# Causal attention layer on eight cores: the first head group's maxima from unsplit fp32 projections, and the maximum's rows spread together with the queries

## The chip, the cores and the metric

One Trainium2 chip, eight cores, one program on all of them. Each core computes a quarter of the queries of one of two sequences. The metric is the device time of the slowest core in microseconds; the execution behind the profile took 72.11 us around a span of 70.6 us from the first to the last instruction of its slowest core.

## The reference, cut to what matters

```python
xn = layernorm(x)                                   # x: 2 x 1024 x 128
Q, K, V = heads(xn @ WQ), heads(xn @ WK), heads(xn @ WV)      # 16 heads of 8
score = einsum('bhqd,bhkd->bhqk', Q, K) / sqrt(8) + causal_mask
score = exp(score - max(score, axis=-1))
score = score / sum(score, axis=-1)
out = einsum('bhqk,bhkd->bhqd', score, V).reshape(B, S, E) @ WO
x = x + out + (fp8(xn) @ fp8(kernel)).astype(bf16) + bias
```

## The kernel before

**Work of a core.** 256 of the 1024 queries (every fourth), all 1024 keys, 16 heads in four groups of four heads (`NG = 4`, `J = 4`), two heads to a "pair". The keys are ordered in eight tiles of 128, the queries in eight strips of 32, so that strip s needs the key tiles 0 to s.

**Start.** x comes in two halves of 512 rows ("lots"), is normalised by VectorE and ScalarE, turned by TensorE (PE), and multiplied by WK (banks 4 and 5 of PSUM, one per lot) and WQ (bank 6). These products are fp32. Each result is then cut into three bf16 parts: copy to bf16, take it off in PSUM with a product by `minus_eye`, copy the rest, and so on (`take_off_keys`, `take_off_queries` on PE; `cut_queries`, `cut_keys` on VectorE; the first lot's keys on ScalarE). A "fill" spreads the parts of one pair over the 128 rows with the 0/1 matrices `select`, in such a way that one bf16 product of 128 rows sums six terms of part times part. Fills of keys (`K`, group, lot) go to `kr` through ScalarE (`take_keys`), fills of queries (`Q`, group) to `qs`. Keys of the groups 2 and 3 are put into `kr` by twelve DMAs on SP instead.

**Maxima.** For each group nine "A" banks (`A_BANKS`, `max_scores`) hold all scores of the four heads, 32 queries by up to 512 keys for each, in the four strips of 32 rows of a bank; a mask is added by products of `consts`. Each product has all 128 rows: its queries come from `qz`, a copy of `qs` in which the other head's 64 rows are zero. For the first group `qz` is written by VectorE and ScalarE, for the others by two DMAs each on SP, behind the twelve of the keys. VectorE reduces each bank (`take_max`, L621 and L618) and joins the halves (`join_max`, L626); GpSimd cuts the negated maximum into three bf16 parts (`split_max`); PE turns them into rows ("turn", `turn_max`, L816, in a bank of the same ring of three); ScalarE copies the rows of three partitions into `qs` (L519, `write_max`), where they meet rows of ones in `kr`, so that the score products subtract the maximum.

**Scores and values.** Each group has five "scores" steps (L842, masks L848): keys by queries, 64-row tiles, two heads at once, into a slot of two banks; ScalarE exponentiates the slot (L503); "values" (L863) multiply by V in fp32 in tiles of 32 columns, two steps behind. When a group is done its sums and products are copied (L495), turned (L826) and divided. Slots form a ring of two (`S_RING`), shared by fills and scores; the A banks, turns and the dense product share a ring of three (`A_RING`).

**What sets the order.** Every engine walks the same list `PLAN`, made by `plan()` from tables such as `FILL_AFTER`, `STEP_AFTER` and `TURN_AFTER`: after which A bank the next fill, step or turn stands. In each engine's queue the instructions run in that order. PE also runs dummy products of zeros (`keep_warm`, L669): 18 at the start and 11 between take-offs and fills.

Of the kernel before, what the change touches and what calls it, by code (L numbers as in the profile page):

```python
# [63 lines left out]
WARM = [18, 3, 2, 0, 0, 6]  # L64
# [3 lines left out]


EYE, MASK, FOLD, ONES = slice(0, 128), slice(128, 256), slice(256, 288), slice(288, 289)  # L70
NCONST = 290
# [17 lines left out]
FIRST_FILLS = [("K", 0, 0), ("Q", 0)]  # L89
FILL_AFTER = {0: ('K', 0, 1), 2: ('K', 1, 0), 4: ('Q', 1), 6: ('K', 1, 1), 7: ('Q', 2), 17: ('Q', 3)}  # L90
V_AFTER = 14
STEP_AFTER = [13, 15, 16, 18, 23, 25, 28, 28, 28, 30, 32, 33, 35, 37, 37, 37, 39, 41, 41, 41]
TURN_AFTER = [11, 20, 30, 37]
DENSE_AFTER = 33

# [30 lines left out]
def plan():  # L126

    ops = [("fill", fill) for fill in FIRST_FILLS]
    turned, steps, total, banks = 0, 0, NG * NSTEP, NG * NA
    m = 0  # L130
    while m < banks or steps < total:
        if m < banks:
            ops.append(("A", m // NA, m % NA))
        if m == V_AFTER:
            ops.append(("V", 1))
        if m in FILL_AFTER:
            ops.append(("fill", FILL_AFTER[m]))
        while turned < NG and m >= TURN_AFTER[turned]:
            ops.append(("turn", turned))
            turned += 1  # L140
        while steps < total and m >= STEP_AFTER[steps]:
            values = [("values", steps - PV_LAG)] if steps >= PV_LAG else []
            g, k = divmod(steps - PV_LAG, NSTEP)
            ops += values + [("scores", steps)] if k == NSTEP - 1 else [("scores", steps)] + values
            if k == 0 and g > 0:
                ops.append(("turn out", g - 1))
            steps += 1
        if m == DENSE_AFTER:
            ops.append(("dense", 0))
        m += 1  # L150
    for n in range(total - PV_LAG, total):
        ops.append(("values", n))
    return ops + [("turn out", NG - 1)]
# [4 lines left out]
UNITS = [op for op in PLAN if op[0] in ("A", "turn", "dense", "turn out")]  # L158
UNIT_AT = {unit: u for u, unit in enumerate(UNITS)}
FREED = [sum(unit[0] != "turn" for unit in UNITS[:u + 1]) for u in range(len(UNITS))]  # L160
SLOTS = [op for op in PLAN if op[0] in ("fill", "scores")]
SLOT_AT = {op: s for s, op in enumerate(SLOTS)}


def layer_kernel(nc, xk, xq, wq, wk, wv, wo, wf, s_in, s_k, bias, consts_in, out):
    ctx = ExitStack()
    with ctx:
# [8 lines left out]
        ones_rows = sb("ones_rows", [128, 1], fp32)  # L176
# [16 lines left out]
        q_parts = sb("q_parts", [128, NP, SQ], bf16)  # L193
        kr = sb("kr", [128, PAIRS, S], bf16)
        qs = sb("qs", [128, PAIRS, SQ], bf16)
        qz = sb("qz", [128, 2, PAIRS, SQ], bf16)
        vr = sb("vr", [128, KT, H * VC + VW - VC], fp32)
        probs = sb("probs", [128, P_RING, 2 * C], fp32)
        half_max = sb("half_max", [128, NG, 2, NS], fp32)
# [33 lines left out]
        K_BANKS, Q_BANK = [A_BANK, A_BANK + 1], A_BANK + 2  # L233
# [11 lines left out]
        qz_zero = sem("qz_zero")  # L245
        half_set = sem("half_set")
# [22 lines left out]
        first_k_taken = sem("first_k_taken")  # L269
        first_q_taken = sem("first_q_taken")  # L270
# [3 lines left out]
        max_left = sem("max_left")  # L274
        max_ready = sem("max_ready")
        max_rows = [sem(f"max_rows{h}") for h in range(2)]
        v_ready = sem("v_ready")
        v_copied = sem("v_copied")
        queries_padded = [sem(f"queries_padded{g}") for g in range(NG)]
# [32 lines left out]
        def write_max(g, h, copy, bank):  # L312
            rows = slice(HALF * h, HALF * h + NP)
            return copy(group_queries(qs, g)[rows].rearrange("p a (s r) -> p a s r", s=NS),
                        bank[rows, :].rearrange("p (s a r) -> p a s r", s=NS, a=2))

        def queries_slot(g):
            return ps_slots[:, SLOT_AT["fill", ("Q", g)] % S_RING, :, 0:SQ]

        @block.sync  # L320
        def _(sp):
# [19 lines left out]
            sp.wait_ge(qz_zero, 1)  # L341
            for op in PLAN:
                if op[0] == "fill" and op[1][0] == "Q" and op[1][1] > 0:

                    g = op[1][1]
                    sp.wait_ge(slot_taken, SLOT_AT[op] + 1)
                    for h in range(2):
# [8 lines left out]
        def _(pool):  # L356
# [6 lines left out]
            pool.tensor_copy(ones_rows[:], consts[:, ONES]).then_inc(eye_cast, 1)  # L363
# [43 lines left out]
            def split_max(g):  # L407

                pool.wait_ge(max_joined, g + 1)
                pool.tensor_copy(max_parts[:, g, :, 0], neg_max[:, g, :])  # L410
                pool.drain()
                pool.tensor_tensor(max_rest[:, g, :], neg_max[:, g, :], max_parts[:, g, :, 0], ALU.subtract)
                pool.tensor_tensor(max_parts[:, g, :, 1], neg_max[:, g, :], max_parts[:, g, :, 0], ALU.subtract)
                pool.drain()
                pool.tensor_tensor(max_parts[:, g, :, 2], max_rest[:, g, :], max_parts[:, g, :, 1], ALU.subtract).then_inc(max_ready, 1)  # L415
# [551 lines left out]
```

## Time and profile before

| | before |
|---|---|
| median of three runs | 71.49 us (71.02 to 72.26) |
| profiled execution | 72.11 us, span 70.6 us |
| spans of the eight cores | 68.0 to 70.6 us |
| PE busy | 57.7 us (82%), 960 products |
| VectorE (DVE) busy | 41.1 us (58%) |
| ScalarE (ACT) busy | 39.0 us (55%) |
| GpSimd (POOL) busy | 27.4 us (39%) |
| HBM traffic | 1.06 MB read, 0.13 MB written |

All times of a trace count from the first instruction of its core. A product's end in the trace is modelled, so that successive products overlap; what one costs in a stream is read from start to start. PEclk is the clock that was granted to TensorE: 1.00 is 2.4 GHz, 0.50 is 1.2 GHz.

### The profile page before, as it was taken

The numbers are of one execution on the slowest core, as the hardware profiler recorded it, in microseconds if no ns is written. First come the engines' busy times: TensorE is split into PE (matmuls) and PEld (weight loads), VectorE is DVE, ScalarE is ACT, GpSimd is POOL, SyncE is SP. The second block draws the span as 40 slices with busy tenths as digits, with TensorE's granted clock in tenths as the row PEclk, the third lists the DMA queues.
The fourth block names the chain that finished last, engine by engine and source line by source line (L and its number), as shares of the span: only waits on it lengthen the run. The fifth ranks groups of instructions, "written<-read, shape, count | busy, mean of one in ns | idle before, by whom it ended". The sixth has DMA issues, their size and how long they took to land.

```text
span 70.6 us, 2608 instructions; the slowest of 8 cores (68.0 to 70.6 us)
## 1 busy us (share of the span) xinstructions
PE 57.7 (82%) x960; PEld 31.9 (45%) x961; DVE 41.1 (58%) x107; ACT 39.0 (55%) x57; POOL 27.4 (39%) x67
## 2 busy tenths in 40 slices
PE   0999399989889954799999769999999299995350
PEld 0334164725223522329565237757574156552330
DVE  2839886169759985863347887886869330040230
ACT  0251598063639570542397543799897198992200
POOL 5999803778630003878601877240000700000000
PEclk9999999999999999755589999999999999999855
DMA  0596340001223243000000300000000000000002
GB/s 0 161 136 146 56 101 0 0 5 55 94 84 109 77 105 80 15 0 5 0 0 9 73 2 9 0 0 9 0 9 0 0 0 9 0 0 9 5 0 74
DMA packets 3100, 2.53 MB, mean 36 GB/s; under 512 B 912, under 2 KB 2448, under 8 KB 3088
## 3 DMA queue, kind: packets, MB, share of 16 engines
q1 hardware_dynamic: 2512, 2.10, 12.1%
q10 hardware_dynamic: 576, 0.27, 2.1%
q8 instruction: 8, 0.13, 0.8%
q14 instruction: 4, 0.03, 0.2%
HBM read 1.06 MB, written 0.13 MB: 17 GB/s over the span
## 4 chain that ended last, share of the span: by engine, by line
PE 61%; DVE 12%; issue 9%; DMA 6%; ACT 4%; POOLq 2%; POOL 2%; DVEq 0%; ACTq 0%
PE ps L863 13%; PE ps L801 12%; PE ps L842 8%; DMA xs<-xk 6%; PE ps L731 5%; DVE half_max L621 4%; PE ps L746 4%; PE ps L686 3%; PE ps L680 3%; PE ps L806 3%; DVE stats L539 2%; PE ps L816 2%; PE ps L906 2%; PE ps L735 2%; ACT qs L519 2%
## 5 line engine op out<-in xcount | busy, mean ns | idle before, releaser
L621 DVE TENSOR_REDUCE half_max<-ps 128x1 f32<-128x512 f32 (+2 forms) x40 | 21.7, 580 | 8.6 <-PE ps L806 5.0
L503 ACT ACTIVATE probs<-ps 128x1024 f32<-128x1024 f32 (+1 forms) x20 | 18.2, 938 | 4.9 <-PE ps L848 4.5
L801 PE MATMUL ps<-kr,qz 128*32 128x512 bf16 (+3 forms) x192 | 13.9, 354 | 2.3 <-DMA qz<-qs 1.4
L863 PE MATMUL ps<-probs,vr 128*32 128x256 f32 (+7 forms) x256 | 11.5, 292 | 0.1
L669 PE MATMUL ps<-idle 128*128 128x512 bf16 x29 | 8.6, 449 | 1.6 <-DVE idle L529 1.6
L410 POOL CAST max_parts<-neg_max 128x8 bf16<-128x8 f32 x4 | 0.8, 199 | 20.3 <-DVE neg_max L626 20.3
L801 PEld LDWEIGHTS ps<-kr,qz 128*32 128x32 bf16 x192 | 4.8, 96 | 7.9 <-issue 6.9
L842 PE MATMUL ps<-qs,kr 64*128 64x256 bf16 (+7 forms) x128 | 7.9, 233 | 0.3
L519 ACT ACTIVATE qs<-ps 3x512 bf16<-3x512 f32 x7 | 4.1, 588 | 5.5 <-PE ps L816 5.4
L471 ACT ACTIVATE kr<-ps,ones_rows 128x1024 bf16<-128x1024 f32 (+1 forms) x4 | 4.0, 1008 | 3.4 <-PE ps L731 3.4
L806 PE MATMUL ps<-consts 128*32 128x128 bf16 x128 | 5.8, 236 | 0.0
L669 PEld LDWEIGHTS ps<-idle 128*128 128x128 bf16 x29 | 3.2, 112 | 5.7 <-issue 3.8
L863 PEld LDWEIGHTS ps<-probs,vr 128*32 128x32 f32 x256 | 4.8, 109 | 1.6 <-issue 0.4
L842 PEld LDWEIGHTS ps<-qs,kr 64*128 64x128 bf16 x128 | 3.3, 95 | 4.5 <-issue 4.2
L646 DVE RECIPROCAL sums_inverse<-ps 128x8 f32<-128x8 f32 x4 | 0.8, 208 | 7.3 <-PE ps L826 7.2
L848 PE MATMUL ps<-consts 64*128 64x64 bf16 x64 | 4.4, 195 | 0.0
L806 PEld LDWEIGHTS ps<-consts 128*32 128x32 bf16 x128 | 3.6, 104 | 0.7 <-issue 0.2
L731 PE MATMUL ps<-k_parts,select 32*128 32x512 bf16 x24 | 3.3, 375 | 0.5 <-ACT k_parts L466 0.3
L816 PE MATMUL ps<-consts,max_parts 128*3 128x64 bf16 x64 | 1.6, 192 | 2.4 <-POOL max_parts L415 2.4
L358 POOL MEMSET kr<- 128x4096 bf16 x1 | 3.5, 3517 | 0.0
L746 PEld LDWEIGHTS ps<-w_sb,xnT 128*128 128x128 f32 x16 | 2.8, 260 | 1.0 <-issue 1.0
L848 PEld LDWEIGHTS ps<-consts 64*128 64x128 bf16 x64 | 3.2, 99 | 0.1
(92 smaller groups left out, 80.4 us busy)
## 6 DMA issues: line engine op xcount, KB each, us to landing
kr<-k_parts SPq DMA_DIRECT2D x12, 64.0 KB
xs<-xk SPq DMA_DIRECT2D x2, 256.0 KB, 4.3
qz<-qs SPq DMA_DIRECT2D x6, 64.0 KB, 2.0
x_own<-xq SPq DMA_DIRECT2D x1, 128.0 KB, 6.5
out<-y SPq DMA_DIRECT2D x1, 128.0 KB, 1.8
consts<-consts_in ACTq DMA_DIRECT2D x1, 72.5 KB, 4.1
w_sb<-wk ACTq DMA_DIRECT2D x1, 64.0 KB, 4.9
w_sb<-wq ACTq DMA_DIRECT2D x1, 64.0 KB, 7.2
```

The lines of the kernel that those rows point to most:

```text
L471: return act.activation(kr[:, 2 * g:2 * g + 2, lot_keys(n)][:, banks, :], slot, ACT.Identity, bias=ones_rows[:, 0:1])
L503: act.activation(probs[:, n % P_RING, :].rearrange("p (b c) -> p b c", b=2)[:, :, 0:used], ps_slots[:, s % S_RING, :, 0:used], ACT.Exp, sc ...
L519: write_max(op[1], h, lambda to, bank: act.activation(to, bank, ACT.Copy), ps_a[:, u % A_RING, :]).then_inc(max_rows[h], 1)
L621: last = dve.tensor_reduce(flat[:, at:at + 1], bank[:, col:col + 128 * tiles], AX.X, ALU.max, negate=True)
L669: pe.matmul(ps[:, bank, :], idle[:, 0:128], idle[:], start=True, stop=True)
L731: last = pe.matmul(ps_slots[:, s % S_RING, a, :], select[rows, 0, pair // groups, part, :], k_parts[rows, part, lot_keys(n)], start=part = ...
L746: last = pe.matmul(ps[:, OUT_BANK, i * 128:(i + 1) * 128], xnT[:, t * 128:(t + 1) * 128], w_sb[:, 2, :], start=True, stop=True)
L801: last = pe.matmul(bank[STRIP * n:STRIP * (n + 1), col:col + tiles * 128], qz[:, h, pair, STRIP * s:STRIP * (s + 1)], tile_keys(pair, firs ...
L806: last = pe.matmul(bank[STRIP * n:STRIP * (n + 1), col:col + 128], consts[:, FOLD], consts[:, MASK], start=False, stop=col == masked[-1], ...
L842: pe.matmul(banks[:, h, at:at + width(t)], tile_keys(2 * g + a, t)[rows], qs[rows, 2 * g + a, STRIP * t:SQ], start=(at == 0), stop=False, ...
L848: last = pe.matmul(banks[:, h, col:col + 2 * width(t)].rearrange("p (a q) -> p a q", a=2)[:, :, 0:STRIP], consts[rows, MASK], fold[rows], ...
L863: last = pe.matmul(ps_out[32 * j:32 * j + 32, STRIP * t:SQ], vr[:, t, VC * (J * g + j):VC * (J * g + j) + VW], probs[:, n % P_RING, at:at ...
```

## The change

Four things are changed.

1. **First group in fp32.** `k_first` (64 rows, 1024 keys) and `q_first` (64 rows, two heads' copies of 256 queries, the other head's rows zero by a factor from `marks`) are copied from the projections as they stand, before they are cut. The first group's A banks multiply these in fp32, in tiles of 32 rows by 32 columns: strips 0 and 1 of a bank from one row group, strips 2 and 3 from the other. `SWAPPED` exchanges the two row groups in every second bank. For the groups 1 to 3 the products read `qs` and `kr` in tiles of 64 rows by 32 columns, exchanged in the same way. `qz`, its memsets and its six DMAs are gone.
2. **Maximum's rows.** "turn" is gone. A new fill `M` of each group spreads the queries a second time and adds the maximum's rows into the same banks (32 products, L727); ScalarE, in two groups together with VectorE, copies the slot into `qm`, which the scores read.
3. **Banks and cuts.** The key projections use banks 0 and 1, the query projection bank 7; the first half's values are projected later. ScalarE makes all key cuts; VectorE makes the last two query cuts between the first group's reduces (`Q_CUTS`).
4. **Order.** `PLAN` is read from a list of words: A a maximum bank, k0/k1/q a take-off, K, Q and M fills, V values' projection, S scores, P values, T a group's turn, D the dense product. The dummy products after the first 18 are gone.

```diff
-WARM = [18, 3, 2, 0, 0, 6]
+WARM = 18
 A_BANKS = [
     [(0, 7, 0, 4)], [(0, 6, 0, 4)], [(0, 5, 0, 4)], [(0, 4, 0, 4)], [(0, 3, 0, 4)],
-    [(0, 7, 4, 4)], [(0, 6, 4, 3), (384, 0, 0, 1)], [(0, 1, 0, 2), (256, 5, 4, 2)], [(0, 4, 4, 1), (128, 2, 0, 3)],
+    [(0, 6, 4, 3), (384, 0, 0, 1)], [(0, 7, 4, 4)], [(0, 4, 4, 1), (128, 2, 0, 3)], [(0, 1, 0, 2), (256, 5, 4, 2)],
 ]
+SWAPPED = {s: i % 2 for i, bank in enumerate(A_BANKS) for _, s, _, _ in bank}
-STEP_AFTER = [13, 15, 16, 18, 23, 25, 28, 28, 28, 30, 32, 33, 35, 37, 37, 37, 39, 41, 41, 41]
+ORDER = """
+A A k1 k0 q A k0 A A K00 k1 q A K10 A A Q1 A K01 A A A K11 V A A Q3 M0 A A Q2 S A A S V A A S S P A
...
-            sp.wait_ge(qz_zero, 1)
...
-                        sp.dma_start(group_queries(qz[:, h, :, :], g)[half_rows(h)], group_queries(qs, g)[half_rows(h)]
-                                     ).then_inc(queries_padded[g], 16)
...
+            def first_keys(n):
+                act.wait_ge(k_projected[n], 1)
+                act.activation(k_first[:, lot_keys(n)], ps[0:HALF, K_BANKS[n], :], ACT.Copy).then_inc(k_first_ready, 1)
...
+            first_keys(0)
+            cut_keys(0, 0)
+            first_keys(1)
+            cut_keys(1, 0)
+            cut_keys(0, 1)
+            cut_keys(1, 1)
+            cut_keys(0, 2)
+            cut_keys(1, 2)
...
+            for h in range(2):
+                last = dve.tensor_scalar(q_first[:, h, :], ps[0:HALF, Q_BANK, 0:SQ], marks[0:HALF, 1 + h:2 + h], None, ALU.mult)
+            last.then_inc(q_first_ready, 1)
...
+            def fill_queries_and_max(g):
...
+                spread(banks, 1, g, q_parts, False)
+                pe.wait_ge(max_ready, g + 1)
+                for s in range(NS):
+                    for a in range(2):
+                        for h in range(2):
+                            y, x = (a, h) if g == 0 else (h, a)
+                            at = HALF * (y ^ SWAPPED[s]) + STRIP * x
+                            last = pe.matmul(banks[HALF * h:HALF * h + NP, a, STRIP * s:STRIP * (s + 1)], max_parts[:, g, s, :],
+                                             consts[:, at:at + STRIP], start=False, stop=(s == NS - 1), skip_group_check=True)
...
                 for m, (col, s, first, tiles) in enumerate(pieces):
+                    queries, keys = slice(STRIP * s, STRIP * (s + 1)), slice(128 * first, 128 * (first + tiles))
                     for n in range(J):
-                        h, pair = n // 2, 2 * g + n % 2
-                        last = pe.matmul(bank[STRIP * n:STRIP * (n + 1), col:col + tiles * 128],
-                                         qz[:, h, pair, STRIP * s:STRIP * (s + 1)], tile_keys(pair, first, tiles),
-                                         start=(m == 0), stop=not masked and m == len(pieces) - 1, skip_group_check=True)
+                        y, x = divmod(n ^ 2 * SWAPPED[s], 2)
+                        if g == 0:
+
+                            rows = slice(GROUP * y, GROUP * (y + 1))
+                            operands = (q_first[rows, x, queries], k_first[rows, keys])
+                        else:
+                            rows = half_rows(y)
+                            operands = (qs[rows, 2 * g + x, queries], kr[rows, 2 * g + x, keys])
+                        last = pe.matmul(bank[STRIP * n:STRIP * (n + 1), col:col + tiles * 128], *operands, start=(m == 0),
+                                         stop=not masked and m == len(pieces) - 1, skip_group_check=True)
```

How the instructions move. On PE, behind the three projections, before the change (`minus_eye` marks take-offs, `select` fills, `idle` dummies, `qz` the maximum banks, `w_sb` as the first name the values' projection):

```order
L686 MATMUL ps<-xnT,w_sb 128x512
L746 MATMUL ps<-w_sb,xnT 128x128 x4
L697 MATMUL ps<-k_parts,minus_eye 128x512
L702 MATMUL ps<-q_parts,minus_eye 128x256
L669 MATMUL ps<-idle 128x512 x3
L697 MATMUL ps<-k_parts,minus_eye 128x512
L669 MATMUL ps<-idle 128x512 x2
L702 MATMUL ps<-q_parts,minus_eye 128x256
L697 MATMUL ps<-k_parts,minus_eye 128x512
L731 MATMUL ps<-k_parts,select 128x512 x6
L735 MATMUL ps<-q_parts,select 128x256 x6
L697 MATMUL ps<-k_parts,minus_eye 128x512
```

The same place of the changed kernel:

```order
L651 MATMUL ps<-xnT,w_sb 128x512
L782 MATMUL ps<-k_first,q_first 32x512 x8
L662 MATMUL ps<-k_parts,minus_eye 128x512 x2
L667 MATMUL ps<-q_parts,minus_eye 128x256
L782 MATMUL ps<-k_first,q_first 32x512 x4
L662 MATMUL ps<-k_parts,minus_eye 128x512
L782 MATMUL ps<-k_first,q_first 32x512 x8
L788 MATMUL ps<-consts 32x128 x4
L695 MATMUL ps<-k_parts,select 128x512 x6
L662 MATMUL ps<-k_parts,minus_eye 128x512
L667 MATMUL ps<-q_parts,minus_eye 128x256
```

Five of the nine maximum banks of the first group now stand ahead of the first fill; before, all nine stood behind the fills of the first keys and queries.

On PE around the first group's maximum rows, before (L801 are maximum banks of the second group, L816 the turn, L842 the first scores):

```order
L801 MATMUL ps<-kr,qz 32x512 x12
L816 MATMUL ps<-consts,max_parts 3x64 x16
L801 MATMUL ps<-kr,qz 32x512 x8
L806 MATMUL ps<-consts 32x128 x4
L842 MATMUL ps<-qs,kr 128x256 x4
```

And in the changed kernel (L782 with `kr,qs` are maximum banks of the second group, L695 fills, L727 the maximum's products, L815 the first scores):

```order
L695 MATMUL ps<-k_parts,select 128x512 x6
L782 MATMUL ps<-kr,qs 32x512 x12
L695 MATMUL ps<-k_parts,select 128x512 x6
L739 MATMUL ps<-w_sb,xnT 128x128 x4
L782 MATMUL ps<-kr,qs 32x512 x8
L788 MATMUL ps<-consts 32x128 x4
L695 MATMUL ps<-q_parts,select 128x256 x12
L727 MATMUL ps<-consts,max_parts 3x32 x32
```

Two key fills, the values' projection, five maximum banks and two query spreads now stand between the first group's last maximum bank and its maximum rows, where three maximum banks stood.

## Rows read from the trace of the kernel before

**Rows 1.** The list of cores: span, and mean clock granted to TensorE.
```profile
core 0: 70.6 us, clock 0.923
core 1: 68.4 us, clock 0.974
```

**Rows 2.** The page's strips, 40 slices of 1.76 us, in tenths.
```profile
PE   0999399989889954799999769999999299995350
PEclk9999999999999999755589999999999999999855
```

**Rows 3.** Stretches: length, busy PE, PEld, DVE, ACT, POOL; clock; last row L669 alone.
```profile
12.86:64.22 51.36, 45.55 (x920) 26.00 (x920) 31.75 (x67) 32.23 (x43) 18.93 (x43) 0.93 0.09 26
28.00:36.00 8.00, 7.24 (x100) 4.32 (x102) 4.30 (x8) 3.49 (x5) 5.66 (x8) 0.57 0.04 10
...
12.86:64.22 51.36, 2.86 (x11) 1.07 (x11) 0.93 0.09 26
```

**Rows 4.** The chain that ended last: start us, length us, what.
```profile
12.00 0.86 PE ps L686 x2
...
18.22 0.68 DVE k_parts L595
...
19.04 0.40 PE ps L801 x4
...
26.67 0.18 DVE neg_max L626
...
28.53 0.40 PE ps L816 x16
...
53.74 0.76 DVE half_max L621 x2
...
54.59 0.18 DVE neg_max L626
...
56.10 0.40 PE ps L816 x16
...
62.74 1.45 PE ps L863 x40
```

**Rows 5.** PE's waits, 12.86 to 64.22: us in total, times, longest; one row.
```profile
PE ps L801 <- DMA qz<-qs: 1.4, 1, 1.4
```

**Rows 6.** Groups by shape, 36 to 64.22 us: busy us, mean ns of one.
```profile
L801 PE MATMUL ps<-kr,qz 128*32 128x512 bf16 x48 | 4.2, 382 | 0.6 <-ACT qs L519 0.4 <-DVE half_max L621 0.2
...
L863 PE MATMUL ps<-probs,vr 128*32 128x256 f32 x32 | 2.6, 390 | 0.1
...
L863 PE MATMUL ps<-probs,vr 128*32 128x32 f32 x32 | 1.1, 207 | 0.0
...
L801 PE MATMUL ps<-kr,qz 128*32 128x128 bf16 x20 | 1.2, 219 | 0.0
```

**Rows 7.** Timeline of PE: start us, length us, what.
```profile
16.66 0.51 PE L735 MATMUL ps<-q_parts,select 32*128 32x256 bf16 x6
17.10 0.39 PE L697 MATMUL ps<-k_parts,minus_eye 128*128 128x512 bf16 x1
...
43.22 0.29 PE L806 MATMUL ps<-consts 128*32 128x128 bf16 x8
43.45 0.39 PE L842 MATMUL ps<-qs,kr 64*128 64x256 bf16 x4
...
43.80 0.65 PE L863 MATMUL ps<-probs,vr 128*32 128x96 f32 x16
...
48.44 0.41 PE L816 MATMUL ps<-consts,max_parts 128*3 128x64 bf16 x16
48.78 0.29 PE L842 MATMUL ps<-qs,kr 64*128 64x128 bf16 x4
```

**Rows 8.** Timelines of VectorE, and of SP's queue.
```profile
12.11 0.42 DVE L588 CAST q_parts<-ps 128x256 bf16<-128x256 f32 x1 [0.52 <-PE ps L692]
...
15.28 8.92 SPq L339 DMA_DIRECT2D kr<-k_parts  x12
```

More of the change, by code:

```diff
@@ L126, in plan @@
 def plan():
[L128 to L153, printed above, removed]
+    ops, done = [], {}
+    for word in ORDER.split():
+        n = done[word] = done.get(word, -1) + 1
+        if word == "A":
+            ops.append(("A", *divmod(n, NA)))
+        elif word[0] in "KQM":
+            ops.append(("fill", (word[0], *map(int, word[1:]))))
+        elif word[0] == "k":
+            ops.append(("off K", int(word[1]), n))
+        else:
+            ops.append(({"S": "scores", "P": "values", "T": "turn out", "V": "V", "D": "dense", "q": "off Q", "w": "warm"}[word], n))
+    return ops
 PLAN = plan()
-UNITS = [op for op in PLAN if op[0] in ("A", "turn", "dense", "turn out")]
+UNITS = [op for op in PLAN if op[0] in ("A", "dense", "turn out")]
 UNIT_AT = {unit: u for u, unit in enumerate(UNITS)}
-FREED = [sum(unit[0] != "turn" for unit in UNITS[:u + 1]) for u in range(len(UNITS))]
 SLOTS = [op for op in PLAN if op[0] in ("fill", "scores")]
 SLOT_AT = {op: s for s, op in enumerate(SLOTS)}
+SHARED = [("fill", ("K", 0, 0)), ("fill", ("M", 0)), ("fill", ("M", NG - 1))]
 def layer_kernel(nc, xk, xq, wq, wk, wv, wo, wf, s_in, s_k, bias, consts_in, out):
@@ L310, in group_queries, with slot_banks @@
             return tile[:, 2 * g:2 * g + 2, :]
[L312 to L318, printed above, removed]
+        def slot_banks(s):
+            return ps_slots[:, (s + 1) % S_RING, :, :]
         @block.sync
@@ L665, in _, with multiply_zeros @@
         def _(pe):
-            def keep_warm(times, bank):
-                for _ in range(times):
-                    pe.matmul(ps[:, bank, :], idle[:, 0:128], idle[:], start=True, stop=True)
+            def multiply_zeros(bank):
+                pe.matmul(bank, idle[:, 0:128], idle[:], start=True, stop=True)
             pe.wait_ge(idle_set, 1)
-            keep_warm(WARM[0], OUT_BANK)
+            for _ in range(WARM):
+                multiply_zeros(ps[:, OUT_BANK, :])
             def turn_x(n):
@@ new lines, in spread, with fill_keys @@
+                        last = pe.matmul(banks[:, a, 0:moving.shape[1]], select[rows, side, pair // groups, part, :], moving,
+                                         start=(part == 0), stop=last_one and part == NP - 1, skip_group_check=True)
+                return last
+            def fill_keys(g, n):
+                s = SLOT_AT["fill", ("K", g, n)]
+                wait_slot(s)
+                pe.wait_ge(select_set, 2)
+                pe.wait_ge(k_cut[n], NP)
+                spread(slot_banks(s), 0, g, k_parts[:, :, lot_keys(n)], True).then_inc(slot_filled, 1)
@@ L810, in turn_max @@
-            def turn_max(g):
-                u = UNIT_AT["turn", g]
-                wait_bank(u)
-                pe.wait_ge(max_ready, g + 1)
-                for s in range(NS):
-                    for h in range(2):
-                        last = pe.matmul(ps_a[HALF * h:HALF * h + NP, u % A_RING, HALF * s:HALF * (s + 1)],
-                                         max_parts[:, g, s, :], consts[:, half_rows(h)], start=(s == 0), stop=(s == NS - 1),
-                                         skip_group_check=True)
@@ L832, in scores @@
                 if step == 0:
-                    for h in range(2):
-                        pe.wait_ge(max_rows[h], g + 1)
+                    wait_taken(("M", g))
+                    if 2 * g < NEAR:
+                        for n in range(2):
+                            wait_taken(("K", g, n))
                 wait_slot(s)
-                banks = ps_slots[:, s % S_RING, :, :]
+                banks = slot_banks(s)
                 for col, t in step_pieces(step):
@@ L928, in core_constants @@
     p = np.arange(128)
-    c[:, EYE] = np.eye(128)
     r = np.arange(STRIP)
     after = np.array(key_order(share))[None, :] > SHARE * r[:, None] + share
+    c[:, EYE] = np.eye(128)
+    for n in range(NGROUP):
+        c[GROUP * n + r, MASK] = np.where(after, MASKED / 2, 0)
     for h in range(2):
-        c[HALF * h + r, MASK] = np.where(after, MASKED / 2, 0)
         c[HALF * h:HALF * h + NP, ONES] = 1
+        c[:, HEADS.start + h] = p % GROUP // DK == h
     c[:, FOLD] = p[:, None] % GROUP == np.arange(GROUP)
```

318 lines of the change are left out of this document (148 added, 170 removed).

## The prediction, made before the changed kernel was run

> **What bounds the kernel now.** I read four views. First the list of cores [rows 1]: the slowest core has the lowest mean clock, 0.923, and the core with the highest, 0.974, is 2.2 us shorter, so TensorE's clock is in the time. Then the strips of the page [rows 2]: PE is busy in nearly every slice, with thin slices near 26 to 28 us and 53 to 56 us, and its granted clock is low just behind the first of them, from about 28 to 36 us. Third the stretches [rows 3]: between the end of the projections (12.86) and the end of the last product (64.22) PE is busy 45.55 of 51.36 us, while VectorE and ScalarE are busy 31.75 and 32.23. Last the chain of work [rows 4] and PE's waits [rows 5]: the first maximum product waits for the third key cut and starts at 19.04; the first group's maxima are joined at 26.85 but their rows are turned at 28.53; the last group's are joined at 54.77 and turned at 56.10, with PE nearly empty meanwhile; and the second group's maxima wait 1.4 us for the padded copy of their queries, a DMA queued on SP behind twelve key DMAs whose issues take 8.92 us [rows 8].
>
> So PE is the bound, but with holes. I therefore make a ledger of PE from 12.86 to 64.22; what follows it (the last turn, the output product, the store) is the same code and keeps its length.
>
> The ledger before, 51.36 us:
> idle, 51.36 - 45.55 = 5.8 [rows 3];
> slow clock, 7.24 us busy at a mean of 0.57 in 28 to 36, so 7.24 x 0.43 = 3.1 [rows 3];
> eleven dummy products, 11 x 0.21 = 2.3 (2.86 with their ends) [rows 3];
> tails: a 128-column product is shown for 219 ns but streams for about 55, so each stop of PE hides some 0.16 us in "busy" [rows 6]; I estimate 20 stops from the thin slices and gaps, 3.2;
> the rest, 51.36 - 5.8 - 3.1 - 2.3 - 3.2 = 37.0, is work.
>
> **The prices.** bf16: (382 - 219) ns for 384 more columns is 0.42 ns a column, so a 512-column bank costs 0.22 with its four strips side by side [rows 6]. fp32: (390 - 207) for 224 columns is 0.82 ns for each of the two passes, so 1.63 ns a column and 0.84 a bank, also with four strips side by side [rows 6]. A change of tile shape: eight mask products from 43.22 should end streaming at 43.33, and the products of another shape start at 43.45; I take 0.1 a change [rows 7].
>
> **The change part by part.**
> (a) First group in fp32, straight from the projections. Nine banks at 0.84 instead of 0.22: +5.6. Two neighbouring banks use opposite row groups, so the second may stream beside the first. In the new order banks (0,1), (3,4) and (6,7) are neighbours; in the last pair the first bank ends in masks on its own tiles, which stand ahead of the second. I count two pairs at 0.75 each: +4.1 in sum; bounds +3.3 (three pairs) and +5.6 (none). No row of before shows 32x32 tiles or eight at once; the nearest is the pair of 64-row tiles of the scores, four of which, 256 wide, take 0.35 with their two masks where one after the other they would take 0.43 alone [rows 7]. That is why I take the pairs as real.
> (b) Other three groups, 64x32 instead of 128x32 tiles. Five neighbour pairs have an unmasked first bank, 5 x 0.16, and some masks overlap: -1.1; bounds 0 and -2.0 (all twelve pairs).
> (c) Maximum's rows spread with the queries. The old turns (four times 16 small products) go, and so does the copy of 3x512 numbers behind them; now each group's queries are spread a second time, into the tile that the scores use. Four such spreads more and one query spread less (the first group has no bf16 queries of its own): 3 x 0.44 = +1.3 (a query fill takes from 16.66 to 17.10 [rows 7]). The 16 small products take 0.34 (from 48.44 to 48.78 [rows 7]); 32 of half the width take between 0.34 and 0.68, I take 0.55: +0.8. Together +2.1; bounds +1.3 and +2.7.
> The Trainium skill, page "TensorE: Matmul & The Clock Gate", section "Wait — 56ns, not 53.3ns?", states that starts are never closer than about 25 ns; by it 32 products would cost 0.8, an estimate, and the sum would be 1.0 us longer. Eight masks of the trace start within 0.29 - 0.22 = 0.07 us, 10 ns apart, and speak against so high a floor here [rows 7].
> (d) Shapes. Counted over the order, PE changes tile shape 59 times before and 73 times after (values and maxima no longer share one): +1.4; bounds 0 and +2.5.
> (e) The eleven dummies go; their 2.3 us are not in the 37.0. The values of the first half only move. Their place was in the shadow of the cuts; now the fp32 banks stand there.
> (f) The padded queries and their six DMAs go: the 1.4 us wait goes. The twelve key DMAs stay, and start when the second lot's first cut is there, about 14.2 (12.86 and two copies of 0.6 on ScalarE, with their hand-overs); their 8.92 us of issues end near 23. The third group is the first to need them; of the 43.5 us of work below, 10.8 are done by 23.8, and the other 32.7 hold the maxima of three groups, so it starts near 31. Hidden; if it were not, PE would stand for what is missing.
> (g) VectorE and ScalarE. ScalarE takes all six key cuts (0.6 each) and two fp32 copies, and loses seven row copies and a padding copy; VectorE loses three key cuts, a padding and a row copy, and gains two fp32 query copies at some 0.42 [rows 8] and two half copies. Both stay near 32 us of work against more than 43 on PE: no term.
>
> Work after: 37.0 + 4.1 - 1.1 + 2.1 + 1.4 = 43.5.
>
> **Waits after.** The 5.8 idle and 3.2 of tails are 9.0 before. The first group: a bank can start when two query copies are done, 12.0 + 2 x 0.42 = 12.9, right behind the projections, instead of 19.04. Up to its last bank PE then has 7.6 - 1.5 + 0.4 (banks, masks) + 1.1 (take-offs) + 1.5 + 0.4 (two key fills, one query fill) + 1.3 (shapes) = 10.8: 23.8, and the join comes near 24.8 instead of 26.85. Behind it PE has 4.3 us of other work (two key fills, five banks, the first half's values, two query spreads) before it needs the split, which took 1.7 [rows 4]; between the last maximum bank and the last group's rows it has seven steps and a spread, about 3, against the last reduce, join and split, 56.10 - 53.74 = 2.4 [rows 4]. So both large holes close. Ring waits and the last copy stay; I take 2.5, bounds 1.5 and 6. The clock fell behind the thin slices, and with these closed I take it as full.
>
> PE's end: 12.86 + 43.5 + 2.5 = 58.9, against 64.22: -5.3. The profiled execution took 72.11 us around its span of 70.6, so 66.8; the median of the runs, 71.49, is 0.6 below it, so **66.2 us**, and a span near 65.3.
>
> **Rivals.**
> 1. The tiles don't run side by side across banks: +1.5 and +1.1 back, 68.8. For it: nothing in the trace shows eight at once. Against: 64-row and 32-column tiles each do. Chance 0.15.
> 2. The clock falls elsewhere, since PE's tiles are smaller and the dummies gone: 3.1 us as before, 69.3. For it: no core's mean clock is near 1, the best is 0.974 [rows 1]. Against: here it fell behind a hole, and not in the dense 36 to 51 us [rows 2]. Chance 0.16.
> 3. The change doesn't do what it says: the maxima don't come earlier for PE's sake, since one bank waits for the reduce three banks before and the copies crowd ScalarE; waits of 6 instead of 2.5: 69.7. Chance 0.10.
> 4. Better packing: three fp32 pairs, the low end of (c), waits of 1.5: -0.8 - 0.8 - 1.0, 63.6, or lower. Chance 0.15.
> 5. Slower than before: each maximum bank is now written by two row groups of the array at once, which no row of before shows (the scores' halves write two banks). If the halves of a bank go one after the other, each bank costs double: 9 x 0.84 + 27 x 0.22 = 13.5, and the pairs' 2.6 are lost, 82; it decides from 6.7 us on, two fifths of that. Chance 0.05.
> The Trainium skill, page "TensorEngine Tiling (Array Packing)", section "Gotcha 1: PSUM Pressure", states that different row tiles cannot access one PSUM bank at the same time; that is rival 5.
>
> **How the numbers follow.** The forecast's own case (64.5 to 68) has the remaining 0.39. The range 63.0 to 70.0 leaves out rival 5, a quarter of rivals 2 and 3 and a part of rival 4, under 0.2. Two per cent is about what a measurement can tell: faster means below 70.1, slower above 72.9. Faster 0.87, same 0.08, slower 0.05.
>
> **What would show it.** First maximum bank started at about 13.0 (19.04 before); first join near 24.8, last near 49 (58.9 less the 9.4 from join to end before [rows 4]); two fp32 banks of a pair starting within 0.1 us of each other (rival 1: 0.84 apart; rival 5: 1.7 for one bank); no low clock between 13 and 59 (rival 2); PE idle under 2 us between these (rival 3); PE's last product near 58.9. If the first group's banks take over 13 us together, (a) was wrong.

## The result, and the profile after

| | before | after |
|---|---|---|
| median on one chip, four runs each | 71.88 us (71.02 to 73.47) | **66.28 us** (65.99 to 66.37) |
| profiled execution | 72.11 us, span 70.6 us | 66.32 us, span 64.7 us |
| PE busy | 57.7 us (82%), 960 products | 55.3 us (85%), 1080 products |
| VectorE busy | 41.1 us | 37.4 us |
| ScalarE busy | 39.0 us | 38.5 us |

The ratio is 0.930, 95% interval 0.922 to 0.937. The forecast was 66.2 us with a span near 65.3. In some executions the cores of one die show a lower clock and the time is some per cent longer; ratios are formed without these, while medians and ranges hold every execution.

The list of cores of the changed kernel (span, mean clock granted to TensorE), answering to [rows 1]:

```profile
core 5: 64.7 us, clock 0.990
```

The strips of its page, 40 slices of 1.62 us, answering to [rows 2]:

```profile
PE   0999679989999899997999969899999889995330
...
PEclk9999999999999999999999999999999999999995
```

The stretch from the projections to PE's last product, and 28 to 36 us (length; busy PE, PEld, DVE, ACT, POOL; clock), answering to [rows 3]:

```profile
12.86:58.79 45.93, 43.64 (x1040) 24.83 (x1040) 29.51 (x66) 31.27 (x42) 18.88 (x43) 1.00 0.07 21
```
```profile
28.00:36.00 8.00, 7.67 (x250) 5.09 (x246) 6.46 (x14) 6.24 (x9) 6.63 (x12) 1.00 0.02 5
```

Three things are to be seen. The low clock from 28 to 36 us is gone: the mean there is 1.00, where it was 0.57. The thin slices near 26 to 28 and 53 to 56 us are gone as well. And PE's last product ends at 58.79 instead of 64.22; what stands behind it is the same code, and takes 5.9 us to the end of the span instead of 6.4. That difference is the output product: on the slowest core of before it ran at a clock of 0.50, and now at 1.00 (before, then after):

```profile
66.78 1.20 PE L906 MATMUL ps<-wo_sb,attT 128*128 128x128 f32 x4 [0.40 <-ACT attT L525]
```
```profile
61.38 0.68 PE L894 MATMUL ps<-wo_sb,attT 128*128 128x128 f32 x4 [0.39 <-ACT attT L490]
```

PE's timeline at the start (start us, length us, what; in brackets the idle time before and what ended it):

```profile
13.19 1.29 PE L782 MATMUL ps<-k_first,q_first 32*32 32x512 f32 x16 [0.37 <-DVE q_first L549]
14.41 0.61 PE L662 MATMUL ps<-k_parts,minus_eye 128*128 128x512 bf16 x2
...
15.06 1.06 PE L782 MATMUL ps<-k_first,q_first 32*32 32x512 f32 x8
16.05 0.39 PE L662 MATMUL ps<-k_parts,minus_eye 128*128 128x512 bf16 x1
...
23.66 0.82 PE L695 MATMUL ps<-k_parts,select 32*128 32x512 bf16 x6
...
27.25 0.66 PE L695 MATMUL ps<-q_parts,select 32*128 32x256 bf16 x12
27.84 0.56 PE L727 MATMUL ps<-consts,max_parts 128*3 128x32 bf16 x32
28.32 0.53 PE L782 MATMUL ps<-kr,qs 64*32 64x384 bf16 x12
...
32.09 0.41 PE L782 MATMUL ps<-kr,qs 64*32 64x512 bf16 x8
32.43 0.40 PE L815 MATMUL ps<-qm,kr 64*128 64x64 bf16 x8
```

(An fp32 product counts twice here, so a bank of four strips is x8, and the pair is the first row.) The maxima start at 13.19 instead of 19.04, right behind VectorE's two query copies. From start to start a pair costs 14.41 - 13.19 = 1.22 us and a bank alone 16.05 - 15.06 = 0.99, each with the change of shape behind it. The join on VectorE, first and last group:

```profile
24.64 0.17 DVE L584 TENSOR_TENSOR neg_max<-part_max 128x8 f32<-128x8 f32 x1
```
```profile
48.69 0.17 DVE L584 TENSOR_TENSOR neg_max<-part_max 128x8 f32<-128x8 f32 x1
```

What is left of PE's waits in the stretch is short (engine and line, what ended the wait: us, times, longest); the 1.4 us for `qz` [rows 5] is not among them:

```profile
PE ps L782 <- issue: 0.5, 1, 0.5
PE ps L782 <- DVE q_first L549: 0.4, 1, 0.4
...
PE ps L815 <- ACT probs L476: 0.3, 1, 0.3
```

### The profile page after: what moved, and what is told of

Same layout as the page of the kernel before. It is cut to its first block, busy times and chain, and to the rows that moved or that the text cites. A ratio compares the mean times of both kernels' runs of the same rounds, so it can differ in the third digit from the quotient of the medians.

```text
span 64.7 us, 2852 instructions; the slowest of 8 cores (62.8 to 64.7 us)
## 1 busy us (share of the span) xinstructions
PE 55.3 (85%) x1080; PEld 30.0 (46%) x1080; DVE 37.4 (58%) x104; ACT 38.5 (60%) x57; POOL 27.5 (42%) x67
## 4 chain that ended last, share of the span: by engine, by line
PE 72%; DMA 7%; issue 6%; DVE 5%; ACT 3%; SPq 1%; DVEq 0%; ACTq 0%
PE ps L782 18%; PE ps L836 15%; PE ps L695 9%; PE ps L815 8%; DMA xs<-xk 7%; PE ps L739 3%; PE ps L727 3%; PE ps L788 3%; PE ps L645 3%; PE ps L797 2%; PE ps L662 2%; PE ps L651 2%; ACT probs L476 2%; DVE stats L501 1%; PE ps L821 1%
## 5 line engine op out<-in xcount | busy, mean ns | idle before, releaser
L579 DVE TENSOR_REDUCE part_max<-ps 128x1 f32<-128x512 f32 (+2 forms) x40 | 21.3, 579 | 7.8 <-PE ps L782 4.6
L815 PE MATMUL ps<-qm,kr 64*128 64x256 bf16 (+7 forms) x128 | 7.2, 224 | 0.7 <-issue 0.3
L782 PE MATMUL ps<-kr,qs 64*32 64x512 bf16 (+3 forms) x144 | 7.3, 330 | 0.5 <-issue 0.5
L633 PE MATMUL ps<-idle 128*128 128x512 bf16 x18 | 5.9, 498 | 1.6 <-DVE idle L494 1.6
L782 PE MATMUL ps<-k_first,q_first 32*32 32x512 f32 (+3 forms) x96 | 6.8, 489 | 0.4 <-DVE q_first L549 0.4
L460 ACT ACTIVATE kr<-ps,marks 128x1024 bf16<-128x1024 f32 (+1 forms) x4 | 4.0, 1008 | 2.3 <-PE ps L695 2.3
L436 ACT ACTIVATE k_parts<-ps 128x512 bf16<-128x512 f32 x6 | 3.4, 591 | 3.1 <-PE ps L662 3.1
L815 PEld LDWEIGHTS ps<-qm,kr 64*128 64x128 bf16 x128 | 3.2, 94 | 4.4 <-issue 4.1
L788 PE MATMUL ps<-consts 64*32 64x128 bf16 (+1 forms) x128 | 4.5, 216 | 0.0
L782 PEld LDWEIGHTS ps<-kr,qs 64*32 64x32 bf16 x144 | 2.6, 90 | 2.9 <-issue 1.9
L788 PEld LDWEIGHTS ps<-consts 64*32 64x32 bf16 (+1 forms) x128 | 3.2, 93 | 0.9 <-issue 0.5
L782 PEld LDWEIGHTS ps<-k_first,q_first 32*32 32x32 f32 x96 | 2.0, 103 | 3.3 <-issue 3.1
```

The lines of the kernel that those rows point to most:

```text
L436: act.activation(k_parts[:, part, lot_keys(n)], ps[:, K_BANKS[n], :], ACT.Copy).then_inc(k_cut[n], 1)
L460: last = act.activation(kr[:, 2 * g:2 * g + 2, lot_keys(op[1][2])][:, pairs, :], slot[:, pairs, :], ACT.Identity, bias=marks[:, 0:1])
L579: last = dve.tensor_reduce(flat[:, at:at + 1], bank[:, col:col + 128 * tiles], AX.X, ALU.max, negate=True)
L633: pe.matmul(bank, idle[:, 0:128], idle[:], start=True, stop=True)
L782: last = pe.matmul(bank[STRIP * n:STRIP * (n + 1), col:col + tiles * 128], *operands, start=(m == 0), stop=not masked and m == len(pieces) ...
L788: last = pe.matmul(bank[STRIP * n:STRIP * (n + 1), col:col + 128], consts[rows, FOLD], consts[rows, MASK], start=False, stop=col == masked ...
```

## The experiments

The theory: (T1) holes closed, with the low clock behind them; (T2) the two row groups side by side; (T3) against these, fp32, second spreads and changes of shape as extra work on PE. The runs stand in three batches, in which the kernel before took 72.04 (1, 2, 4, 6), 72.43 (3, 5, 7, 9) and 71.74 us (8, 10, 11, 12) as a median; it scatters more than the changed kernels do. Across batches I therefore give differences of medians or spans, and the ratio beside them.

**1. No exchange of row groups.** Every bank takes the same row group for the same strips.

```diff
-SWAPPED = {s: i % 2 for i, bank in enumerate(A_BANKS) for _, s, _, _ in bank}
+SWAPPED = {s: 0 for i, bank in enumerate(A_BANKS) for _, s, _, _ in bank}
```

and the mask products likewise.

> The changed kernel, but the two row groups are not exchanged in every second bank, so neighbouring banks use the same tiles. If neighbouring banks really stream side by side and PE is the bound: the two fp32 pairs (1.5 us) and the five bf16 pairs with their masks (1.1 us) come back, 66.3 + 2.6 = 68.9. If the other engines set the pace of the maxima, or the banks never ran side by side: 66.3, within 0.4.

Measured: 68.69 us (68.36 to 69.26), ratio 0.958 (0.944 to 0.972), span 66.7. PE's timeline:

```profile
13.05 1.92 PE L782 MATMUL ps<-k_first,q_first 32*32 32x512 f32 x16 [0.37 <-DVE q_first L549]
14.90 0.60 PE L662 MATMUL ps<-k_parts,minus_eye 128*128 128x512 bf16 x2
```

The pair takes 14.90 - 13.05 = 1.85 instead of 1.22: side by side across banks is real and saves 0.63 a pair. The whole edit costs 2.0 us of span and 2.4 of median, against 2.6 in the forecast (1.5 and 1.1). Rival 1 falls. Each bank here is written by two row groups too, and costs (1.85 - 0.1) / 2 = 0.88, hardly more than the 0.84 of four strips from one, where rival 5 wanted the double: rival 5 falls.

The first group's stretch, and the one from there to PE's last product (length, busy PE, and so on as above), first in this run and then in the changed kernel:

```profile
13.05:25.37 12.32, 12.32 (x152) 4.29 (x153) 7.17 (x14) 5.37 (x9) 5.25 (x12) 1.00 0.20 66
25.37:60.80 35.43, 34.81 (x894) 21.20 (x888) 22.25 (x51) 25.50 (x33) 13.34 (x30) 1.00 0.02 4
```
```profile
13.19:23.66 10.47, 10.28 (x152) 4.09 (x154) 6.86 (x14) 5.38 (x9) 5.26 (x12) 1.00 0.21 72
23.66:58.79 35.13, 33.36 (x894) 20.71 (x888) 22.32 (x51) 25.62 (x33) 13.35 (x30) 1.00 0.02 6
```

With the exchange PE is busy 2.04 us less in the first group. That is three pairs' worth and not two: the pair whose first bank ends in masks gains as well. In the later groups PE is busy 1.45 less, but it also stands more there (1.77 us idle instead of 0.62), so that only 0.30 of it reaches the end.

**2. The first group's maxima from bf16.** The copies are rounded, so the first group's maxima are slightly off, which the softmax divides out; all else stands.

```diff
-            k_first = sb("k_first", [HALF, S], fp32)
+            k_first = sb("k_first", [HALF, S], bf16)
```

and `q_first` likewise.

> The changed kernel with k_first and q_first rounded to bf16 (the first group's maxima are then only near the true ones, which the softmax divides out again). If PE is the bound there: the 4.1 us that fp32 costs come back less what the cuts on ScalarE hold up, so between 62.2 and 64.5. If the first group's stage is set by the cuts and VectorE's reduces: 66.3, within 0.4.

Measured: 69.55 us (69.20 to 70.67); the profiled execution took 69.20, 2.9 **more** than the changed kernel's median. Neither expectation held. The strips, and the stretch 20 to 28 us:

```profile
PE   0999799769899999998999999897999999983500
...
PEclk9999999997555555579999999999999999999855
```
```profile
20.00:28.00 8.00, 8.00 (x80) 2.90 (x77) 4.79 (x11) 3.55 (x4) 2.50 (x6) 0.50 0.13 44
```

A bank now streams in a quarter of the time, and PE waits for ScalarE's key cuts (PE's waits, 12.86 to 40 us):

```profile
PE ps L662 <- ACT k_parts L436: 0.7, 2, 0.4
```

The strips are thin at 12 to 15 us, and behind that the clock stands at 0.50 from about 16 to 30. All eight cores show a low stretch, with means of 0.87 to 0.91.

**3. The same, with nine dummies among the first group's banks.** An order with nine more words `w`, each one dummy product of 512 columns.

```diff
-A A k1 k0 q A k0 A A K00 k1 q A K10 ...
+A A w w k1 k0 q A w w k0 A w A w K00 w k1 w q A w K10 ...
```

> The bf16 first group (69.6 us with a low clock from about 17 to 28 us) with nine dummy products between its take-offs, fills and first banks, 1.9 us in all. If the fp32 products' worth is that they keep TensorE's clock up: the clock stays at 1.00 and the time comes to 66.3 or below, since the low stretch goes; if the four-row-group bf16 banks are slow for another reason: 69.6 plus up to 1.9.

Measured: 65.03, 67.24, 64.99 and 68.25 us; ratio 0.897 (0.889 to 0.906), formed from the first and the third. In the profiled execution (65.03) the clock is full; the strip, and the first join:

```profile
PEclk9999999999999999999999999999999999999997
```
```profile
23.10 0.17 DVE L584 TENSOR_TENSOR neg_max<-part_max 128x8 f32<-128x8 f32 x1
```

So in experiment 2 it was the clock: the same banks with 9 x 0.21 = 1.9 us more to do are 4.2 us faster (65.0 against 69.20). Beside the two best executions fp32 costs 1.3 us (66.28 - 65.0; 2.3 by the ratios); the join, at 23.10 instead of 24.64, says 1.5. Gross, fp32 adds nine banks at some 0.65 less the pairs, about 4 (an estimate); about half of that stands where bf16 needs dummies or waits for cuts. Nor is the bf16 kernel always that fast: in its other two executions one or two cores had a mean clock of 0.935 to 0.951, and the median of all four, 66.14, is no better than 66.28. Why the clock fell on those cores was not settled.

**4 and 5. Only the clock, in the kernel before.** Eight dummies ahead of the first turn, and then seven ahead of the wait for `qz`.

```diff
+                        if g == 1:
+                            for _ in range(7):
+                                pe.matmul(bank, idle[:, 0:128], idle[:], start=True, stop=True)
                         pe.wait_ge(queries_padded[g], 32)
```

> The kernel before, with eight dummy products (1.7 us) on PE while it waits for the first group's maxima, just ahead of the first turn. If the low clock from 28 to 36 us follows from this hole: the granted clock there is 1.00 and the kernel gains up to 3.1 us less some 0.3 for dummies that end late, 71.5 to 69.0. If the clock falls whatever PE does: no change, or 0.3 slower.

> The kernel before, with seven dummy products (1.5 us) on PE ahead of the wait for the second group's padded queries, where the trace of before shows PE stopped from 25.5 to 27.1. The eight dummies of the run before stood 3 us later, behind that stop, and the clock had already fallen. If the low clock follows from this first stop: clock 1.00 from 28 to 36 us, and 2 to 3 us faster than before, 72.0 to 69.5. If it falls whatever PE does: no change.

Measured, eight ahead of the turn: 73.38 us (72.56 to 73.89), ratio 1.011 (0.992 to 1.031), unclear. In its trace PE had already stood for 2.01 us for `qz`, and the dummies themselves ran at the low clock:

```profile
27.61 1.47 PE L801 MATMUL ps<-kr,qz 128*32 128x512 bf16 x12 [2.01 <-DMA qz<-qs]
29.56 3.19 PE L815 MATMUL ps<-idle 128*128 128x512 bf16 x7 [0.48 <-DVE half_max L621]
```

They stood behind the stop that they should have filled. Seven ahead of the wait: 71.82 us (70.28 to 72.51), ratio 0.976 (0.959 to 0.993), a gain, but not surely one of 2%:

```profile
26.45 1.46 PE L795 MATMUL ps<-idle 128*128 128x512 bf16 x6 [0.16 <-issue]
27.83 0.83 PE L804 MATMUL ps<-kr,qz 128*32 128x512 bf16 x12
```
```profile
28.00:36.00 8.00, 6.67 (x148) 4.16 (x140) 5.49 (x10) 4.66 (x6) 6.11 (x11) 1.00 0.08 19
```

The clock from 28 to 36 is 1.00 instead of 0.57 [rows 3]. So the low clock of the kernel before followed the stop ahead of the second group. (The twelve bank products start 0.8 later than before, 27.83 instead of 27.07, but this core's projections had ended 0.6 later too, at 13.47; the dummies held the products up by 0.2.) What the low clock cost can be read where PE does the same work, from the first turn to the first values. Those values, and the stretch (length, busy PE, and so on), before and here:

```profile
36.28 0.64 PE L863 MATMUL ps<-probs,vr 128*32 128x256 f32 x8
```
```profile
28.53:36.28 7.75, 7.52 (x107) 4.52 (x107) 3.97 (x8) 3.77 (x5) 5.37 (x7) 0.56 0.01 2
```
```profile
34.80 0.64 PE L866 MATMUL ps<-probs,vr 128*32 128x256 f32 x8
```
```profile
29.30:34.80 5.50, 4.81 (x107) 3.23 (x107) 3.93 (x8) 3.46 (x5) 4.62 (x7) 1.00 0.01 2
```

It cost 7.75 - 5.50 = 2.25 us and not 3.1. At the full clock PE is busy 2.7 less, but it stands 0.69 instead of 0.23, since it now meets waits that the low clock had hidden. From the end of the projections to PE's last product the run takes 2.0 less than before (51.36 and 49.35), and the span is 70.6 - 68.7 = 1.9 shorter (1.7 by the ratio). This stretch at a full clock also tells what PE's work in the kernel before was:

```profile
13.47:62.82 49.35, 44.38 (x926) 25.24 (x927) 31.70 (x67) 32.20 (x43) 18.87 (x43) 1.00 0.09 27
```

**6. The padding DMAs on GpSimd's queue**, in the kernel before, to take them out from behind the twelve key DMAs.

```diff
+            pad_queries(1)
+            pad_queries(2)
             split_max(0)
```

> The kernel before, with the padded copies of the queries issued by GpSimd instead of SP, so that they don't stand behind the twelve key DMAs. If the 1.4 us wait of the second group's maxima is on the path: 1.0 to 1.4 us faster, and more if the shorter hole also keeps the clock up (up to 3.1 more). If the maxima's split, which ends at 28.4, comes last there anyway: no change.

Measured: 75.09 us (74.48 to 75.51), ratio 1.044 (1.030 to 1.057), slower. GpSimd's timeline:

```profile
26.13 1.03 POOL L410 DMA_DIRECT2D qz<-qs  x2 [1.09 <-ACT qs L491]
27.14 0.22 POOL L400 CAST max_parts<-neg_max 128x8 bf16<-128x8 f32 x1
30.70 0.20 POOL L402 TENSOR_TENSOR max_rest<-neg_max,max_parts 128x8 f32<-128x8 f32 x1 [3.33 <-issue]
```

The split of the first group's maximum stops for 3.33 us between its first and second instruction, just behind the two issues. What the removed 1.4 us wait alone is worth stays open: this run put another stop in its place.

**7. The first group late again.** The changed kernel with the first group's banks behind the take-offs and first fills, as before the change.

```diff
-A A k1 k0 q A k0 A A K00 k1 q A K10 A A Q1 A K01 ...
+k0 k1 q k0 k1 q K00 K10 A A A A A A A Q1 A A K01 ...
```

> The changed kernel with its first group's banks behind all cuts and two key fills, as in the kernel before (take-offs, fills, then the banks), and both query cuts ahead of the reduces. If what the change gains is holes closed by starting before the cuts: PE stands for some 4 us while ScalarE and VectorE cut (13 to 19 us), less what the stage saves in changes of shape (0.6), so 66.3 + 3.4 = 69.7, and perhaps a low clock behind that. If the order is worth nothing: 66.3, within 0.5.

Measured: 74.79 us (74.37 to 75.41, six executions). The cores of one execution differ:

```profile
core 0: 73.0 us, clock 0.844
...
core 4: 65.0 us, clock 0.987
```

It is so in each of the six executions: two to four cores, 20 of 48 in all and on both dies, have a mean clock of 0.84 or 0.85 and spans of 71.6 to 73.8, and they set the time. No core of the other kernels of this batch is below 0.90. Core 0 and core 4 did the same until the clock of core 0 fell at 16 us: from 12 to 16 PE is busy 2.71 of 4.00 us on both, with stops of 0.9 and 0.35 for ScalarE's key cuts. So the late order costs most through the clock. What it costs by itself shows on cores at a full clock: the median of the cores 4 to 7 is 65.0, and 63.5 in the changed kernel, so 1.5 us.

**8. Late, with nine dummies among the take-offs.**

```diff
-k0 k1 q k0 k1 q K00 K10 ...
+w k0 w k1 q w w k0 w k1 w w q w w K00 K10 ...
```

> The changed kernel with its first group behind the cuts, as before, now with nine dummy products (1.9 us) in the holes between the take-offs. Without them some cores had a low clock from about 19 to 35 us and 73 us of span, and the others had spans of 65.0. If the late order costs by its holes and these feed the clock: all cores at a full clock and spans near 65.5, a time near 67.3, 1.0 above the changed kernel. If the low clock there comes from elsewhere: some cores stay at 73.

Measured: 67.75 us (67.52 to 68.28), ratio 0.932 (0.919 to 0.945), spans 64.8 to 66.6, mean clocks 0.97 to 1.00. The join:

```profile
26.75 0.17 DVE L586 TENSOR_TENSOR neg_max<-part_max 128x8 f32<-128x8 f32 x1
```

That is 2.1 us behind the early order's, and the median is 1.5 behind, as the cores at a full clock in experiment 7 had it. With the dummies the low clock came back on none of the 32 cores of these four executions. So it needed the holes among the take-offs, and it cost some 7 us more (74.79 against 67.75); why it fell on some cores and not on others stays open.

**9 and 10. What a change of shape costs.** The changed kernel with twelve dummies between the second and fourth group's banks, in two clumps of six (74 changes of tile shape over the order), or one at a time (87).

```diff
-... V A A S S P A / A P M1 A A A S P S A A P P S ...
+... V w w w w w w A A S S P A / A P M1 A A A S P S w w w w w w A A P P S ...
```

> The changed kernel with twelve dummy products (12 x 0.21 = 2.6 us) on PE in two clumps of six in the second and third group's stage. If PE is the bound there: 66.3 + 2.6 = 68.9. If a reduce or the slots set the pace: under 1 us slower.

> The changed kernel with the same twelve dummy products as in the run before, but one at a time between maximum banks, scores and values of the second and third group, so that PE changes tile shape 87 times instead of 74. At 0.1 us a change this costs 1.3 us more than the clumps, which took 68.1: 69.4. If a change of shape costs nothing where something waits anyway: 68.1, within 0.4.

Measured: clumped 68.06 us (68.03 to 68.22), ratio 0.940 (0.935 to 0.945); one at a time 69.43 us (69.16 to 69.71), ratio 0.953 (0.943 to 0.963). Twelve dummies of 0.21 are 2.6 us of PE's time and cost 1.8 (slowest spans 66.3 and 64.7: 1.6; by the ratios 0.7): PE is mostly the bound in this stretch, not always. One at a time they cost 1.37 more (spans 67.8 and 66.3: 1.5; by the ratios 0.9), so 13 changes cost 0.105 each, with 0.07 as the low end. The difference also holds what one placement hides in waits better than the other, which was not separated. The forecast's 0.1, read from one place, is borne out.

**11. A better order.** ScalarE waits 1.21 us for a values step in the changed kernel, since the scores behind it are not there; the chain runs through it:

```profile
37.92 0.53 issue
...
38.94 0.84 PE ps L836 x24
...
40.30 1.03 ACT probs L476
...
41.47 0.40 PE ps L815 x8
```
```profile
39.86 0.39 ACT L468 ACTIVATE raw<-ps 128x256 f32<-128x256 f32 x1 [1.21 <-PE ps L836]
```

The edit puts the next scores ahead of those values.

```diff
-A S P S A A P P S A S A S P P A A M2
+A S P S A A P S P A S A S P P A A M2
```

> The changed kernel with two words of its order exchanged in the second group's stage: the scores of the seventh step go ahead of the fifth step's values, so that ScalarE can exponentiate them instead of standing (1.2 us) for the copy of the first group's sums. If that stop sets the pace behind it (PE waits 0.5 and 0.4 us there): 0.5 us faster, 65.8. If VectorE's reduces are the ones awaited: no change.

Measured: **65.55 us** (65.49 to 66.16), ratio 0.901 (0.892 to 0.911), spans 63.0 to 63.9. ScalarE now has an exponential to do first:

```profile
39.52 1.02 ACT L476 ACTIVATE probs<-ps 128x1024 f32<-128x1024 f32 x1 [0.87 <-PE ps L821]
40.44 0.38 ACT L468 ACTIVATE raw<-ps 128x256 f32<-128x256 f32 x1
```

This beats the kernel before and the changed one, by 0.7 us in the medians; the intervals of the two ratios, 0.892 to 0.911 and 0.922 to 0.937, do not meet. The gain was read off one wait of ScalarE's, not off PE's busy time.

**12. That order with experiment 3's bf16 and dummies.**

> The bf16 first group with nine dummy products and the exchanged words: the first join came 1.5 us earlier with the former, the last join 0.8 earlier, and the exchange should give up to 0.5. Both together 1.0 to 1.8 us faster than the changed kernel, near 65.0. If the clock falls on some core, as this order's gaps are short of products: 66 to 68.

Measured: 66.44 us (65.65 to 67.77), ratio 0.901 (0.893 to 0.908), formed from the two best. These, 65.65 and 65.67, are no better than those of experiment 11. The other two, 67.20 and 67.77, have cores with mean clocks down to 0.928; in the profiled one (67.20) the clock of core 4 stands at 0.50 from 22.0 to 28.8 us. So the gains of experiments 3 and 11 do not add, and with the better order fp32 costs no more than bf16 with its dummies.

## Why the prediction was right, point by point

**The bound and the holes: right.** Experiment 5 shows that the low clock followed the stop ahead of the second group. After the change the stop and the low clock are gone, the first join stands at 24.81 (forecast 24.8), the last at 48.86 (near 49), the end of PE at 58.79 (58.9).

**The early start: right.** First bank at 13.19 (13.0); the first group's last bank and masks make way at 23.66 (23.8). The third group starts at 32.09 (31), nine microseconds behind the key DMAs' last issue:

```profile
14.07 8.91 SPq L314 DMA_DIRECT2D kr<-k_parts  x12
```

**Pairs: mechanism right, number and size off.** A pair saves 0.63, not 0.75, but three pairs gain in the first group and not two, and a bank costs 0.99 - 0.1 = 0.89, not 0.84; two 512-column banks of a later group take 32.43 - 32.09 - 0.1 = 0.24, where 0.28 was implied. All exchanges together give 2.0 to 2.4 at the end, forecast 2.6; but they take 3.5 off PE's busy time, and the rest comes back as waits (experiment 1).

**Maximum's rows: right sign, too dear.** The 32 products take 28.32 - 27.84 = 0.48, not 0.55, and where the queries' fill and the second spread are neighbours the two take 27.84 - 27.25 = 0.59, not 0.88. With the other spreads read in the same way the term is +1.5, not +2.1. 32 starts in 0.48 are 15 ns apart. The Trainium skill, page "TensorE: Matmul & The Clock Gate", section "Wait — 56ns, not 53.3ns?", puts the least spacing at about 25 ns; the measurement decides, and it is lower for these products of 32 columns.

**Shapes: price right, count off.** 0.105 a change (experiments 9 and 10; 0.07 at the low end), forecast 0.1. But in the traces PE changes its tile shape 63 times before, where 59 were counted, and 73 times after, so ten changes came and not fourteen: +1.0, not +1.4.

**The clock's term: mis-sized.** The ledger took 3.1 us for the slow clock by counting all busy time at it. The same products at a full clock take 2.25 less, as a part of the gain turns into waits (experiment 5).

**Work and waits: both missed, and the misses cancel.** The stretch is 45.93 long with 2.29 idle; with some ten stops at 0.16, an estimate by the forecast's own rule, waits are 3.9 and work is 42.0. Forecast were 2.5 and 43.5. The step that failed is "Work after: 37.0 + 4.1 - 1.1 + 2.1 + 1.4 = 43.5", and in it the added terms. The remainder 37.0 held: experiment 5 is the kernel before at a full clock with 18 dummies, so its work with the tails of its stops is 44.38 - 18 x 0.21 = 40.6, against 37.0 + 3.2 = 40.2. The added terms, +6.5 in the forecast, came to about +4.6: PE is busy 43.64 - 40.6 = 3.0 more, and ten stops fewer at 0.16 hide 1.6 of work. Term by term, again as estimates: the first group's banks and masks +3.8 (6.4 against 2.6, read from start to start without changes of shape), the exchanges of the later groups -2.1 instead of -1.1 (1.45 of busy time, and four stops more), rows +1.5, shapes +1.0, together +4.2.

The waits failed the other way. Part of what the added terms did not cost, PE spent standing: without the exchange it is busy 3.5 us more and stands 1.3 us less (0.99 and 2.29 in the whole stretch, experiment 1). The marker "PE idle under 2 us" missed too, by 0.3. That 45.93 agrees with 46.0 is in part luck.

**Outside the ledger: two more misses that cancel.** What stands behind the last product was to keep its length; it takes 5.9 us instead of 6.4, by the clock. So the span is 64.7 and not 65.3. And the median was put 0.6 below the profiled execution, as before, while now both are alike (66.28 and 66.32). That the median came within 0.1 of 66.2 is luck to that extent.

**Rivals.** 1 and 5 are refuted by experiment 1. Rival 5's rule (the Trainium skill, page "TensorEngine Tiling (Array Packing)", section "Gotcha 1: PSUM Pressure") would make a bank of two row groups cost 1.7; by this case's 0.88 (experiment 1) it does not bind two row groups that write different strips of one bank. Rival 2 did not come for this kernel, but was near: with bf16 in place of fp32, or with the late order, each one step away, the clock did fall and cost about 3 us (experiment 2) and 7 us (experiments 7 and 8). Rival 3 did not come: PE waited for ScalarE 0.3 us in this stretch. Rival 4 got its third pair and nearly the low end of (c), but wanted waits of 1.5, and had 3.9.

## What to carry to other kernels

Where an engine waits for a chain at the start, look for a form of the next work that needs less of that chain, even at four times the price per column: about half of the price was free, because the work stood where waits or dummies would have stood, and it kept the clock up. Price terms from start to start, count changes of tile shape (0.1 us each here), and give neighbouring banks opposite row groups. What is taken off the busiest engine is not all taken off the time: of 3.5 us that the exchange took off PE, 2.0 reached the span. A run that fills one hole of the old kernel (experiment 5) measures two lines of a ledger at once, the clock's and the work's, and could have stood ahead of the forecast.

## What the runs showed of the hardware that was not expected

- **Less work can be slower.** bf16 banks in place of fp32 made the kernel 2.9 us slower, with a granted clock of 0.50 from about 16 to 30 us, and nine dummies gave back 4.2 (experiments 2 and 3).
- **A low clock can last while PE is busy, and two cores with the same program and the same stops can differ.** In experiment 7 on core 0 it stood at 0.50 from 16 to 36 us, with PE busy all the time, while core 4, busy just as much in the four microseconds before, ran on at 1.00:

```profile
16.00:36.00 20.00, 20.00 (x186) 7.72 (x189) 9.39 (x17) 5.18 (x7) 6.62 (x16) 0.50 0.12 39
```
```profile
16.00:36.00 20.00, 19.09 (x386) 10.04 (x382) 15.20 (x30) 11.24 (x15) 10.82 (x24) 1.00 0.12 40
```

- **Two small DMAs issued by GpSimd** were followed by a stop of 3.33 us on that engine (experiment 6).
- **Two row groups into one bank** cost next to nothing: 0.88 us a bank without the pair's gain (experiment 1), 0.84 from one row group [rows 6].
